# Leaky scores through a linear and a positive half, with the positive half made by GpSimd

**Profiler page.** The page is one execution under the profiler, slowest core; times in us unless marked ns, Lnnn a source line. Parts: engine busy times, 40 slices in busy tenths (PEclk is TensorE's granted clock), DMA queues, the critical chain, the costliest instruction groups (busy, mean ns, idle before and its releaser), DMA issues. The chain is left out here.

```text
span 713.0 us, 12471 instructions
## 1 busy us (share of the span) xinstructions
PE 637.2 (89%) x3662; PEld 531.5 (75%) x3662; DVE 546.5 (77%) x1437; ACT 499.0 (70%) x1021; POOL 238.7 (33%) x223
## 2 busy tenths in 40 slices
PE   7997949998869987989989999999966999989994
PEld 6883449888858876767768999987755777759894
DVE  4985868999846674778787888877766989847896
ACT  3886747878756657777787776766545999934666
POOL 5024224334404452443443333333235666300000
PEclk9998979999989998999999999999995999999998
DMA  5630011111000000000000000000000000000122
GB/s 149 172 88 29 0 31 50 40 45 44 1 1 1 0 1 0 1 0 0 0 1 0 1 1 1 1 0 1 1 0 1 3 5 4 11 12 28 48 75 89
DMA packets 32633, 16.73 MB, mean 23 GB/s; under 512 B 1949, under 2 KB 32585, under 8 KB 32585
## 3 DMA queue, kind: packets, MB, share of 16 engines
q1 hardware_dynamic: 31528, 15.63, 7.5%
q10 hardware_dynamic: 1056, 0.52, 0.2%
HBM read 11.69 MB, written 4.46 MB: 23 GB/s over the span
## 5 line engine op out<-in xcount | busy, mean ns | idle before, releaser
L1202 ACT ACTIVATE G<-pG,lstm_b 128x512 f32<-128x512 f32 (+1 forms) x252 | 155.8, 635 | 67.4 <-PE pG L1191 56.6
L1191 PE MATMUL pG<-H_hi,WT_hi 128*128 128x512 f32 (+2 forms) x252 | 96.5, 383 | 14.9 <-POOL H_lo L1263 9.1
L1191 PE MATMUL pG<-H_hi,WT_lo 128*128 128x512 f32 (+2 forms) x252 | 95.5, 379 | 0.0
L1191 PE MATMUL pG<-H_lo,WT_hi 128*128 128x512 f32 (+2 forms) x252 | 95.3, 378 | 0.0
L1263 POOL TENSOR_TENSOR H_lo<-G,H_hi 128x512 f32 (+2 forms) x36 | 49.5, 1376 | 91.7 <-DVE H_hi L1232 91.7
L1266 POOL TENSOR_TENSOR S_lo<-G,S_hi 128x512 fp32r<-128x512 f32 (+1 forms) x36 | 45.5, 1263 | 80.2 <-DVE S_hi L1234 80.2
L1191 PEld LDWEIGHTS pG<-H_hi,WT_hi 128*128 128x128 f32 x252 | 48.4, 192 | 25.9 <-issue 13.1
L1229 DVE TENSOR_TENSOR G<-G 128x512 f32<-128x512 f32 (+1 forms) x72 | 45.1, 626 | 20.0 <-ACT G L1208 18.2
L131 DVE BATCH_NORM_STATS2 n_st<-z 128x6 f32<-128x128 f32 x256 | 55.8, 281 | 2.2
L1191 PEld LDWEIGHTS pG<-H_hi,WT_lo 128*128 128x128 f32 x252 | 48.3, 192 | 8.6
L1191 PEld LDWEIGHTS pG<-H_lo,WT_hi 128*128 128x128 f32 x252 | 48.5, 192 | 7.7
(11 more groups left out here) (234 smaller groups left out, 1681.2 us busy)
## 6 DMA issues: line engine op xcount, KB each, us to landing
xs_c<-in_x_dram SPq DMA_DIRECT2D x16, 256.0 KB, 2.8
out_dram<-os_ SPq DMA_DIRECT2D x16, 256.0 KB, 2.3
xs_a<-in_x_dram SPq DMA_DIRECT2D x14, 256.0 KB, 3.1
Wn<-in_L_gnn_Wih_dram SPq DMA_DIRECT2D x4, 256.0 KB, 3.9
Wn<-in_L_gnn_Whh_dram SPq DMA_DIRECT2D x3, 256.0 KB, 2.9
xs_a<-in_x_dram ACTq DMA_DIRECT2D x2, 256.0 KB, 3.8
score_rows<-sT SPq DMA_DIRECT2D x16, 16.0 KB, 1.4
eT<-score_rows SPq DMA_DIRECT2D x2, 128.0 KB, 2.1
```

Source lines behind the costliest of these rows:

```text
L1191: ins = pe.matmul(cols(pG[ts.slot][g], ts), w, h, start=(i == 0), stop=(i == len(parts) - 1))
L1202: act.activation(cols(G[:, ts.slot, g, :], ts), cols(pG[ts.slot][g], ts), ACT.Tanh if g == G_ else ACT.Sigmoid, bias=lstm_b[:, 4 * ts.pi + ...
```

**Old kernel.**

- profiled execution: 714.72 us
- its span: 713.0 us
- mean granted TensorE clock: 0.958 of full speed
- PE, TensorE matmul, busy: 637.2 us (89%)
- DVE, VectorE, busy: 546.5 us (77%)
- ACT, ScalarE, busy: 499.0 us (70%)
- POOL, GpSimd, busy: 238.7 us (33%)

**Task.**

```python
x = _layernorm(x + _L2_gnn_ref(x, adj, ...), axis=-1)
# _L3_gnn_ref(H, W_lin, W_val, a, W_out, A0, src, dst)
Xq = (H @ W_lin.T).reshape(bt, n, h, dh)      # 4 heads of 32
Xv = (H @ W_val.T).reshape(bt, n, h, dh)
Qs = Xq[:, src]
Kt = Xq[:, dst]
e = jnp.einsum('behd,hd->beh', jax.nn.leaky_relu(Qs + Kt, 0.2), a)
e = e + jnp.log(A0[src, dst] + EPS)[None, :, None]
# ... softmax of e over the edges of one src, Vt = Xv[:, dst], segment_sum, @ W_out.T
```

**Patch.** The score is rewritten: leaky(z) = 0.2 z + max(0.8 z, 0). ScalarE writes L_lin = 0.2 z for a whole tile in one 1024-wide operation out of a two-bank PSUM tile. GpSimd makes L_pos = max(4 L_lin, 0) in one 1024-wide operation with two arithmetic steps. TensorE multiplies both with one 32-column weight, at a column position of the array and a group of 32 PSUM partitions of its own for each batch, so there are eight score matmuls a tile where there were four. Queries and values are written together in one operation per half tile, each to its own place, for the high part (ScalarE) and for the low part (VectorE). The layernorm is applied by GpSimd straight into XS, which drops ScalarE's apply and GpSimd's copy into XS and its low part of the values. Scores are copied from 128 partitions and stored by four transfers a tile. The block's pipelines are written out without a loop, and some set-up tiles move to a shorter scope.

```diff
-            V_hi, V_lo = (H[:, :, :, :].rearrange("p g t b -> p (g t b)").rearrange("p (b d) -> p b d", d=P) for H in (H_hi, H_lo))
             att = l3.sb("att", [P, EC, NB * HEADS])
             soft_buf = SoftmaxBuffers(l3)
-            sT = l3.sb("sT", [BH, 2, NE])
+            sT = l3.sb("sT", [P, 2, NE])
...
-                x3 = sc.sb("x3", [P, 2, TB, P])
-                x3T_hi = sc.sb("x3T_hi", [P, 2, TB, P], F32R)
-                x3T_lo = sc.sb("x3T_lo", [P, 2, TB, P], F32R)
-                x3l_done = sc.sem("x3l_done")
-                Q_hi = sc.sb("Q_hi", [P, 2, TB, P], F32R)
-                Q_lo = sc.sb("Q_lo", [P, 2, TB, P], F32R)
-                V = sc.sb("V", [P, 2, TB, P])
-                L = sc.sb("L", [P, 2, 2, TC])
+                W_hi, W_lo = (W[:, :, :].rearrange("p k c -> p (k c)") for W in (WT_hi, WT_lo))
+                x3T_hi, x3T_lo = (W[:, 0:2 * TC].rearrange("p (s b d) -> p s b d", s=2, b=TB) for W in (W_hi, W_lo))
+                L_lin = sc.sb("L_lin", [P, 2, 2 * TC])
+                L_pos = sc.sb("L_pos", [P, 2, 2 * TC])
                 n2 = Norm(sc, "n2", eps[:, 0:1])
                 pT = sc.ps("pT")
                 pX = sc.ps("pX")
                 pQV = [sc.ps(f"pQV{i}") for i in range(2)]
-                pE = [sc.ps(f"pE{i}") for i in range(2)]
+                pE = sc.ps("pE", [P, 2 * TC])
...
+                def two_places(T, t, s, q):
+
+                    slot, home = TB * s + 2 * q, QS + TB * t + 2 * q
+                    return bass.AP(T, slot * P, [[(QS + NB) * P, P], [P, 2], [(home - slot) * P, 2], [1, P]])
+
+                def by_half(bank):
+                    return bank[:, :].rearrange("p (b v d) -> p b v d", b=2, v=2)
...
-                        def keep(t, s, j, at):
-                            pool.wait_ge(x3_done, TB * t + TB)
-                            pool.tensor_copy(XS[:, ds(t * TB, TB), :], x3[:, s, :, :]).then_inc(kept, 1)
-
-                        def v_low(t, s, j, at):
-                            pool.wait_ge(qv_copied, 2 * t + 2)
-                            pool.wait_ge(hs_done, GT * at[0] + GT)
-                            tl = ds(t * TB, TB)
-                            pool.tensor_tensor(V_lo[:, tl, :], V[:, s, :, :], V_hi[:, tl, :].bitcast(F32), ALU.subtract).then_inc(v_lo, 1)
-                        pipeline(pool, NT, [(0, whole), (4, v_low), (2, keep)])
+                        def apply2(t, s, j, at):
+
+                            pool.wait_ge(n2.sh_done, t + 1)
+                            for b in range(TB):
+                                pool.tensor_scalar(XS[:, TB * t + b, :], z2[:, s, b, :], n2.rs[:, s, b:b + 1], n2.sh[:, s, b:b + 1],
+                                                   ALU.mult, ALU.add).then_inc(x3_done, 1)
+
+                        def positive(t, s, j, at):
+                            if late(t):
+                                pool.wait_ge(s_ps, t - 1)
+                            pool.wait_ge(lin_done, t + 1)
+                            pool.tensor_scalar(L_pos[:, s, :], L_lin[:, s, :], (1.0 - SLOPE) / SLOPE, 0.0, ALU.mult, ALU.max).then_inc(pos_done, 1)
+                        pipeline(pool, NT, [(0, whole), (1, apply2), (4, positive)], straight=NT)
...
                         def gather(t, s, j, at):
+                            if t:
+                                pe.wait_ge(lin_done, t)
                             for q in range(2):
-                                pe.wait_ge(q_lo, 2 * t + q + 1)
-                                if late(t) or t:
-                                    pe.wait_ge(l_done, 2 * t + q - 1)
+                                pe.wait_ge(qv_lo, 2 * t + q + 1)
                                 for b in (0, 1):
-                                    for i, part in enumerate((Q_hi, Q_lo)):
-                                        ins = pe.matmul(pE[q][:, NE * b:NE * b + NE], part[:, s, 2 * q + b, :], srcdstT[:, :], start=(i == 0), stop=(i == 1))
-                                ins.then_inc(e_ps, 1)
+                                    for i, T in enumerate((T_hi, T_lo)):
+                                        ins = pe.matmul(pE[:, NE * (2 * q + b):NE * (2 * q + b) + NE], T[:, TB * s + 2 * q + b, :], srcdstT[:, :], start=(i == 0), stop=(i == 1))
+                            ins.then_inc(e_ps, 1)
 
                         def score(t, s, j, at):
-                            if late(t):
+
+                            if t:
                                 pe.wait_ge(s_sb, t)
-                            elif t:
-                                pe.wait_ge(s_sb, 1)
-                            for q in range(2):
-                                pe.wait_ge(l_done, 2 * t + q + 1)
-                                for b in (0, 1):
-                                    u = 2 * q + b
-                                    ins = pe.matmul(pS[0:BH, 0:NE], a_heads[:, u, :], L[:, s, q, NE * b:NE * b + NE], start=(u == 0), stop=(u == TB - 1))
+                            pe.wait_ge(lin_done, t + 1)
+                            pe.wait_ge(pos_done, t + 1)
+                            for b in range(TB):
+                                for i, L in enumerate((L_lin, L_pos)):
+                                    ins = pe.matmul(pS[HR * b:HR * b + HR, 0:NE], a_heads[:, :], L[:, s, NE * b:NE * b + NE],
+                                                    start=(i == 0), stop=(i == 1), tile_position=(0, HR * b))
                             ins.then_inc(s_ps, 1)
                         pipeline(pe, NT, [(1, turn), (4, gather), (2, turn_x), (3, project), (5, score),
-                                           (5, at_tiles({13: lambda: soft.turn(pe), 14: lambda: soft.maximum(pe)}))])
+                                           (5, at_tiles({13: lambda: soft.turn(pe), 14: lambda: soft.maximum(pe)}))], straight=NT)
...
-                        def apply2(t, s, j, at):
-                            if late(t):
-
-                                act.wait_ge(kept, t - 1)
-                                act.wait_ge(trx_done, t - 1)
-                            n2.apply_act(act, z2[:, s, :, :], x3[:, s, :, :], t, s, x3_done)
...
-                                act.wait_ge(v_lo, t - 1)
+                                act.wait_ge(e_ps, t - 1)
+
                             act.wait_ge(hs_done, GT * at[0] + GT)
                             for q in range(2):
                                 act.wait_ge(qv_ps, 2 * t + q + 1)
-                                if late(t):
-                                    act.wait_ge(e_ps, 2 * t + q - 3)
-                                both = pQV[q][:, :].rearrange("p (b v d) -> p b v d", b=2, v=2)
-                                act.copy(Q_hi[:, s, 2 * q:2 * q + 2, :], both[:, :, 0, :])
-                                act.copy(V[:, s, 2 * q:2 * q + 2, :], both[:, :, 1, :])
-                                act.copy(V_hi[:, ds(t * TB + 2 * q, 2), :], both[:, :, 1, :]).then_inc(qv_copied, 1)
-
-                        def scale(t, s, j, at):
-                            for q in range(2):
-                                act.wait_ge(e_ps, 2 * t + q + 1)
-                                if late(t):
-                                    act.wait_ge(s_ps, t - 1)
-                                act.mul(L[:, s, q, :], pE[q][:, :], SLOPE).then_inc(zs_done, 1)
+                                act.copy(two_places(T_hi, t, s, q), by_half(pQV[q])).then_inc(qv_hi, 1)
+
+                        def leaky(t, s, j, at):
+
+                            if late(t):
+                                act.wait_ge(s_ps, t - 1)
+                            act.wait_ge(e_ps, t + 1)
+                            act.mul(L_lin[:, s, :], pE[:, :], SLOPE).then_inc(lin_done, 1)
 
                         def copy_s(t, s, j, at):
                             act.wait_ge(s_ps, t + 1)
                             if late(t):
-                                act.wait_ge(s_out[s], 16 * j)
-                            act.copy(sT[:, s, :], pS[0:BH, 0:NE]).then_inc(s_sb, 1)
-                        pipeline(act, NT, [(4, scale), (1, root), (2, copy_x), (3, high), (1, apply2), (5, copy_s), (5, at_tiles({15: lambda: soft.exp(act)}))])
+                                act.wait_ge(s_out[s], 16 * TB * j)
+                            act.copy(sT[:, s, :], pS[:, 0:NE]).then_inc(s_sb, 1)
+                        pipeline(act, NT, [(1, root), (4, leaky), (2, copy_x), (3, high), (5, copy_s), (5, at_tiles({15: lambda: soft.exp(act)}))], straight=NT)
...
-                                both = pQV[q][:, :].rearrange("p (b v d) -> p b v d", b=2, v=2)
-
-                                dve.wait_ge(qv_copied, 2 * t + q + 1)
-                                dve.tensor_tensor(Q_lo[:, s, 2 * q:2 * q + 2, :], both[:, :, 0, :], Q_hi[:, s, 2 * q:2 * q + 2, :].bitcast(F32), ALU.subtract).then_inc(q_lo, 1)
-
-                        def leaky(t, s, j, at):
-                            for q in range(2):
```

(78 more changed lines are left out.)

**Estimate beforehand.** GpSimd was to bound the block: 1.27 + 4 x 0.71 + 3.6 = 7.7 us a tile, 2.4 us more than before, over 14 tiles 34 us more; predicted 750 us, range 733 to 763 us.

**Outcome.** The kernel now needs 3.3% more time.

The changed kernel takes 739.04 us (median of 4 runs, 737.93 to 739.97) against 715.33 us for the kernel before in the same comparison (713.58 to 717.75). The ratio is 1.0326, with a 95% interval of 1.0298 to 1.0354, so it is 23.7 us slower.

The account below looks back on a forecast made before the run.

Parts of the forecast that it names:

- the engine and its largest term: In the changed block GpSimd becomes the limit at 7.7 us a tile; its 1024-wide positive half takes about 3.6 us.
- the applies: On GpSimd in the changed block, four 128-wide two-step layernorm applies per tile, about 0.71 us each.
- the count of 14: About 14 of the block's 16 tiles run at the full rate, each 2.4 us longer: 34 us more.
- TensorE's scores: Eight score matmuls cost 3.8 us if run one after the other, giving TensorE about 7.2 us a tile, under GpSimd.
- what lies behind GpSimd: In the block, work taken from ScalarE and VectorE would let both run below 5 us a tile.
- way to the other side: Wide two-step GpSimd operations near plain-copy rate and column positions overlapping on TensorE; VectorE paces at 4.5 to 5 us, about 710 us.

**Why the prediction was right, and where its steps missed.**

**The main cause.** The kernel got 23.7 us slower (715.33 to 739.04 us) because the change filled GpSimd. In the changed block GpSimd is busy 19.15 of 20 us, where it had been 11.79, and a tile takes 6.92 us where it had taken 5.27. Its work is 3.63 us for the positive half, 1.74 us for four applies and 1.27 us for the add, 6.64 us plus gaps. When the positive half alone was made cheaper, by dropping its multiplication, the operation went from 3.63 to 2.77 us and the kernel to 725.48 us. When the applies alone went back to ScalarE, it took 725.19 us. When ScalarE made the positive half, after its copy of x and its high part, it took 710.38 us with a tile of 4.93 us, against 738.17 us with the same order and the positive half on GpSimd.

A rival is the ring between ScalarE and VectorE that is described further down. Its own length is 5.85 us, but in the changed kernel VectorE's small operation n_sh is held for 1.08 us more inside GpSimd's add, and 5.85 + 1.08 = 6.93 us is the tile too. Two things speak against it as the cause. In two of the eleven full tiles n_sh starts 0.8 us later than in the others: GpSimd's starts don't move, and the next n_sh follows 6.15 us later, so the ring can go round faster than 6.92 us. And with L_lin moved out of the ring, and n_sh at 0.16 us in nearly all tiles, the kernel still took 738.17 us. So the ring ran at GpSimd's pace and didn't set it.

**Right: the engine and its largest term.** The prediction said that GpSimd becomes the limit, by summing its operations per tile, and forecast 750 us in a range of 733 to 763. The 1024-wide operation was put at 3.6 us from set-up operations of 128 to 256 elements, and took 3.63 us.

**Mis-sized: the applies.** Four 128-wide applies were put at 0.71 us each, 2.84 us a tile, and took 1.74 us for the four, a start every 0.43 us. The term came from a one-step operation of the same width that takes 608 ns in the set-up, plus a second step, and that rule doesn't hold for a multiply and add. That is 1.10 us a tile too much. The gaps between GpSimd's entries, 0.28 us a tile, were put at nothing and took back a part of it, so the sum was 6.92 and not 7.7 us, 1.65 us above the old tile and not 2.4. Fourteen tiles at 1.65 us would make 23 us. The block as a whole, from its first add to the end of its last score copy, went from 98.7 us (535.96 to 634.64) to 121.6 us (537.77 to 659.32), which is 22.9 us: eleven distances at the full rate give 18 us of it and the fill and the drain of the pipeline the rest, so that the count of 14 came out right is in part luck. Of the 11 us by which 750 was too high, 14 x 0.75 = 10.5 us are these two terms: 15.4 us too much for the applies, less 3.9 us for the gaps, with 1 us left to rounding and to the other entries.

**Wrong: TensorE's scores.** The prediction counted eight score matmuls at twice what four had cost, 3.8 us, if they ran one after the other, and kept an overlap for its way to the other side. In the changed kernel they run from 598.20 to 599.30 us, 1.1 us in all, where four took 1.90 us before. The trace, eight records each of the two halves:

```profile
598.20 0.66 PE L1380 MATMUL pS<-L_lin,a_heads 128*32 128x256 f32 x8 [1.85 <-POOL L_pos L1329]
...
598.63 0.67 PE L1380 MATMUL pS<-L_pos,a_heads 128*32 128x256 f32 x8
```

The length of a record is modelled (about 380 ns before and after, and they overlapped before too), so what counts is when they start. Before, one record starts every (1.90 - 0.38) / 7 = 0.22 us. Now four start within 0.07 us, and the next four 0.22 us later: at 598.20, 598.42, 598.63 and 598.85 us. Each of the four batches has 32 columns of the array of its own, so the four run side by side. The Trainium skill, TensorE: Matmul & The Clock Gate, section "Part 3: Packing small matmuls — row/col tiling", states that matmuls in distinct column groups run at the same time, with 2.38 times the speed measured for three such tiles. The trace agrees: twice the matmuls took 0.58 of the time. It saved nothing here, since TensorE was not the limit.

**Wrong: what lies behind GpSimd.** The prediction took ScalarE and VectorE to be free below 5 us a tile once work was taken from them, by their busy time. Busy time was the wrong measure. With the positive half moved from GpSimd to ScalarE, right behind L_lin, and no other edit, the kernel took 737.53 us, hardly less than the changed kernel, though no engine was busy more than 13.4 of 20 us. The cause is a ring: ScalarE's root waits for VectorE's statistics, L_lin and L_pos stand behind the root in ScalarE's list, the copy of x behind them, and VectorE waits for the copy of x before it can go on to the next statistics. That ring is 5.85 us with L_lin in it (measured in the run with the applies on ScalarE, where GpSimd waits 0.87 us a tile) and 6.94 us with L_pos in it too. Putting the copy of x and the high part ahead of L_lin and L_pos took both out of the ring, and the same work took 710.38 us. In the changed kernel the ring was covered by the 6.92 us of GpSimd, so the measured time didn't depend on it.

**The way to the other side.** The prediction saw about 710 us as possible if wide two-step operations ran on GpSimd near the rate of its plain copies and the four column positions overlapped on TensorE. The overlap came. The other condition didn't: 3.63 us for 1024 elements, where a plain copy of 512 took 0.61 us in the kernel before. The 710.38 us of the reordered kernel came by another way, without that operation on GpSimd.

**What to carry to other kernels.**

Add up, for each engine, the durations of everything it would do in one step of the pipeline, by operation and width, before work is moved to the engine with the lowest share of the span: GpSimd was at 33% of the span and 59% of the stage, and 5.4 us of new work a tile, for 1.9 us taken away, overfilled it. Then look for rings: where two engines wait for each other once a step in their fixed orders, everything listed between the two waits is in the ring, and a low busy share doesn't shorten it. When taking work from the apparent limit brings nothing, look whether it was put into such a ring, and test the order and the move separately and together.

**What the runs showed of the hardware.**

- A TENSOR_SCALAR of 1024 fp32 elements on GpSimd took 3632 ns with multiply and maximum, 3786 ns with the two constants in columns, and 2766 ns with the maximum alone. Multiply and add over 128 elements with two column operands took 448 ns, less than the 608 ns of a one-step multiplication of the same size in the set-up. The runs don't explain that difference.
- VectorE's n_sh, an operation on four elements that takes 160 ns otherwise, took 1240 ns in nine of the eleven full tiles of the changed kernel, where it started 0.05 us into GpSimd's add, and ended with it. In the other two it started 0.8 us into the add, took 480 ns, and again ended with it. The timeline of the changed kernel:

```profile
605.05 1.27 POOL L1316 TENSOR_TENSOR hs<-T_hi,T_lo 128x512 f32<-128x512 f32 x1
...
605.10 1.24 DVE L152 SCALAR_TENSOR_TENSOR n_sh<-n_mv,n_rs 128x4 f32<-128x4 f32 x1
```

  n_sh ends at 606.34 us and the add at 606.32 us. The Trainium skill, SBUF — State Buffer, section "SBUF: two separate sides", calls the port pair that VectorE and GpSimd share an "exclusive lock", not a split of bandwidth, held for a whole instruction, by GpSimd's operation or by VectorE's, whichever started first; it counts a VectorE operation with two SBUF inputs in where GpSimd's reads SBUF. For the add, which reads two tiles, the trace agrees, with 1.08 us lost. For GpSimd's positive half, which reads one, it doesn't, and the measurement decides. With the applies on ScalarE the same n_sh starts in the middle of it in each full tile and takes 160 ns:

```profile
592.18 3.63 POOL L1329 TENSOR_SCALAR L_pos<-L_lin 128x1024 f32<-128x1024 f32 x1 [0.86 <-ACT L_lin L1414]
...
593.34 0.16 DVE L152 SCALAR_TENSOR_TENSOR n_sh<-n_mv,n_rs 128x4 f32<-128x4 f32 x1
```

  The runs don't show what in the two GpSimd operations makes the difference. The hold costs the changed kernel little, since the applies behind n_sh could not have started before the add ended. In the kernel with the new order alone n_sh is out of the way, and the applies follow the add without the gap of 0.12 us.
